# Attention with stored weight parts, key blocks on ScalarE, and scores issued one batch ahead

**Profiler page.** How to read it: one execution, slowest core, us unless ns; L and a number is a source line. 1 busy time by engine, 2 the same in 40 slices (tenths; PEclk the granted TensorE clock), 3 DMA queues, 4 the chain that set the end, 5 groups by cost and what they waited for, 6 DMA issues and landing times. The chain is left out here.

```text
span 3494.6 us, 43238 instructions
## 1 busy us (share of the span) xinstructions
PE 3291.5 (94%) x16777; PEld 2783.9 (80%) x16777; DVE 1781.5 (51%) x2334; ACT 761.8 (22%) x1006; POOL 726.7 (21%) x484
## 2 busy tenths in 40 slices
PE   7989897879998899999999999999999789999999
PEld 6768785658887788888888788888888667889999
DVE  2766667513422455555555655555555494333222
ACT  2323232221100422222212421222221222320000
POOL 3423343204200311111112511111111362000000
PEclk9989998889999899999999799999999789999999
DMA  3314232267321522222223632222322323343332
GB/s 130 98 45 135 70 106 61 86 224 243 126 94 60 150 68 73 68 68 67 72 68 91 174 77 68 68 74 68 77 68 67 120 95 94 97 157 97 121 109 73
DMA packets 249767, 340.92 MB, mean 98 GB/s; under 512 B 71476, under 2 KB 168884, under 8 KB 247092
## 3 DMA queue, kind: packets, MB, share of 16 engines
q1 hardware_dynamic: 245524, 315.68, 30.9%
q0 software_dynamic: 4128, 23.60, 2.2%
HBM read 305.37 MB, written 57.44 MB: 104 GB/s over the span
## 5 line engine op out<-in xcount | busy, mean ns | idle before, releaser
L1417 DVE TENSOR_TENSOR swiglu_y_acc<-swiglu_y_acc,swiglu_d_ps 128x512 f32<-128x512 f32 x704 | 479.1, 686 | 571.9 <-PE swiglu_d_ps L1524 548.5
L1522 PE MATMUL swiglu_gu_ps<-swiglu_xh,swiglu_wts 128*128 128x512 f32 (+1 forms) x1504 | 572.4, 383 | 27.0 <-DVE swiglu_xl L1399 26.7
L1524 PE MATMUL swiglu_gu_ps<-swiglu_xh,swiglu_wts 128*128 128x512 f32 (+1 forms) x1504 | 566.4, 379 | 0.0
L1523 PE MATMUL swiglu_gu_ps<-swiglu_xl,swiglu_wts 128*128 128x512 f32 (+1 forms) x1504 | 566.2, 378 | 0.0
L1189 POOL TENSOR_TENSOR swiglu_wts<-swiglu_raws,swiglu_wts 32x1024 fp32r<-32x1024 f32 x88 | 216.7, 2463 | 1081.7 <-ACT swiglu_wts L1263 1081.7
L1522 PEld LDWEIGHTS swiglu_gu_ps<-swiglu_xh,swiglu_wts 128*128 128x128 f32 (+1 forms) x1504 | 279.8, 186 | 79.7 <-DVE swiglu_xl L1399 16.3
L1524 PEld LDWEIGHTS swiglu_gu_ps<-swiglu_xh,swiglu_wts 128*128 128x128 f32 (+1 forms) x1504 | 279.9, 186 | 57.5
L1523 PEld LDWEIGHTS swiglu_gu_ps<-swiglu_xl,swiglu_wts 128*128 128x128 f32 (+1 forms) x1504 | 280.3, 186 | 50.7 <-issue 0.2
L305 POOL TENSOR_TENSOR attn_wl<-attn_wr,attn_wh 128x1024 fp32r<-128x1024 f32 x80 | 194.4, 2433 | 458.8 <-ACT attn_wh L343 458.8
L1522 PE MATMUL swiglu_d_ps<-swiglu_ph,swiglu_wts 128*128 128x512 f32 x672 | 270.4, 402 | 7.1 <-DVE swiglu_y_acc L1417 7.1
L1524 PE MATMUL swiglu_d_ps<-swiglu_ph,swiglu_wts 128*128 128x512 f32 x672 | 263.3, 392 | 0.0
(11 more groups left out here) (372 smaller groups left out, 6333.0 us busy)
## 6 DMA issues: line engine op xcount, KB each, us to landing
swiglu_raws<-in_WguT SPq DMA_DIRECT2D x86, 512.0 KB, 4.0
attn_wr<-in_attn_w SPq DMA_DIRECT2D x80, 512.0 KB, 3.8
swiglu_raws<-own_lora_b SPq DMA_DIRECT2D x264, 128.0 KB, 4.0
conv_toep<-krev SPq DMA_DIRECT2D x32, 1024.0 KB, 5.6
swiglu_raws<-in_WdT SPq DMA_DIRECT2D x44, 512.0 KB, 3.7
moe_x<-own_x SPq DMA_DIRECT2D x8, 2048.0 KB, 12.1
own_lora_b<-in_lora POOLq DMA_DIRECT2D x32, 352.0 KB, 3.0
attn_x_tok<-in_x SPq DMA_DIRECT2D x8, 1024.0 KB, 6.8
```

The costliest lines, as they stand in the source:

```text
L1417: tt(y, y, d_ps[:, bank, :], ALU.add).then_inc(added, 1)
L1522: mm(out, wh, rh, start=start, stop=False)
L1523: mm(out, wh, rl, start=False, stop=False)
L1524: return mm(out, wl, rh, start=False, stop=stop)
```

**Starting point.**

| quantity | value |
|---|---|
| median of three runs | 3493.25 us (3489.05 to 3494.21) |
| the profiled execution, its own time | 3496.19 us |
| its span | 3494.6 us |
| its mean granted TensorE clock | 0.962 |
| PE busy | 3291.5 us (94%) |
| DVE, ACT, POOL busy | 1781.5, 761.8, 726.7 us |
| ACT high parts of weights (L343) | 80 of 1044 ns |
| POOL low parts of weights (L305) | 80 of 2433 ns |
| weight blocks loaded in attention | 80 of 512 KB |
| end of the attention stage | about 725 us |

**Computes.**

```python
w = weights[subjects]                              # _L0_cond_ref: one 64x64 matrix a batch
x_mixed = jnp.einsum('bct,bcd->bdt', x, w)
# _L0_attn_ref(x_mixed, Wq, Wk, Wv, Wo): 32 heads of 32, 8 key/value heads
q, k = _apply_rope(q, cos, sin), _apply_rope(k, cos, sin)
k_h, v_h = jnp.repeat(k, 4, axis=1), jnp.repeat(v, 4, axis=1)
scores = jnp.einsum('bhqd,bhkd->bhqk', q, k_h) / math.sqrt(32)
attn = jax.nn.softmax(jnp.where(causal, finfo.min, scores), axis=-1)
ctx = jnp.einsum('bhqk,bhkd->bhqd', attn, v_h)
out = ctx @ Wo
...
x = x + _L0_attn_ref(_L0_cond_ref(x, itok_B_0_30, L0_cond_weights), Wq, Wk, Wv, Wo)
x = x + _L0_ffn_ref(_L0_cond2_ref(x, ...), ...)
x = x + _L1_attn_ref(_L1_cond_ref(x, ...), ...)
x = x + _L1_ffn_ref(_L1_cond2_ref(x, ...), ...)
```

**Change tried.** One list, `order`, now holds every step of every engine. In it "s" is a batch's scores and the first half of its softmax (`shift`), "e" the exponent, "p" the second half (`normalise`), "t" the transpose and "pv" the product with values. Inside a turn the order is t(u-1), s(u+1), pv(u-1), e(u+1), p(u). Group 0 splits its weights as before and stores both parts to DRAM; groups 1 to 3 load both parts (`fresh` is group 0). The blocks of keys are four copies of ScalarE into a zeroed tile. The first eight mixing matrices are issued from three queues, the later ones from GpSimd. `prob`, `top` and `den` have three buffers in place of two. The table "headblk" is gone.

```diff
+    def turn(u, *fills):
+        work = [("t", u - 1), ("s", u + 1), ("pv", u - 1), ("e", u + 1), ("p", u)]
+        for f in fills:
+            work += f
+        return work
+
+    order = mix(0, 0, KC) + qkv(0, 0, 12)
+    order += [("s", 0), ("e", 0)] + qkv(1, 0, 1) + [("s", 1), ("e", 1), ("p", 0)] + qkv(1, 1, 2)
+    order += [("t", 0), ("s", 2), ("pv", 0), ("e", 2), ("p", 1)] + qkv(1, 2, 4)
+    for u in (2, 3, 4):
+        order += turn(u, qkv(1, 2 * u, 2 * u + 2))
+    order += turn(5, qkv(1, 10, 11)) + turn(6, qkv(1, 11, 12), mix(2, 0, 2)) + turn(7, mix(2, 2, 6))
+    for gr in (1, 2):
+        u = KC * gr
+        order += turn(u, mix(gr + 1, 6, KC), wo(gr - 1, 0, 3))
+        order += [("t", u), ("s", u + 2), ("e", u + 2), ("p", u + 1)] + wo(gr - 1, 3, KC) + [("pv", u)] + qkv(gr + 1, 0, 2)
+        for i in (2, 3, 4, 5):
+            order += turn(u + i, qkv(gr + 1, 2 * i - 2, 2 * i))
...
+            order += [("t", 22)] + qkv(3, 11, 12) + [("pv", 22), ("p", 23), ("t", 23), ("s", 24), ("pv", 23), ("e", 24), ("s", 25), ("e", 25), ("p", 24)]
+            order += wo(2, 0, 1)
+    for u in range(25, BATCH - 1):
+        order += turn(u, wo(2, u - 24, u - 23))
+    order += [("t", 30)] + wo(2, 7, 8) + [("pv", 30), ("p", 31), ("t", 31), ("pv", 31)] + wo(3, 0, KC)
...
             def load_w(n):
-                kind, gr, j = WEIGHT[n]
-                sp.dma_start(wr[:, n % NW, :, :], g["attn_w"][j + (12 if kind == "wo" else 0)]).then_inc(w_in[n % NW], 16)
+                if fresh(n):
+                    sp.dma_start(wr[:, n % NW, :, :], g["attn_w"][place(n)]).then_inc(w_in[n % NW], 16)
+                else:
+                    sp.dma_start(wh[:, n % NW, :, :].bitcast(F32), g["dram"]["attn_wh"][place(n)].rearrange("p (k n) -> p k n", n=P)).then_inc(w_in[n % NW], 16)
+                    sp.dma_start(wl[:, n % NW, :, :].bitcast(F32), g["dram"]["attn_wl"][place(n)].rearrange("p (k n) -> p k n", n=P)).then_inc(w_in[n % NW], 16)
...
             for n, w in enumerate(WEIGHT):
                 sp.wait_ge(pj_full, BANK[w] + 1)
+                if n + 1 < len(WEIGHT) and fresh(n + 1):
+                    store_w(n + 1)
+                if fresh(n):
+                    sp.wait_ge(w_st[n % NW], 32 * sum(fresh(m) for m in range(n % NW, n + 1, NW)))
                 if n + NW < len(WEIGHT):
                     load_w(n + NW)
...
         def _(pool):
+            mix_in_place(pool, 0, (6, 7), mix_in_p)
+            for w in order:
+                if w in (("qkv", 0, 1), ("s", 1), ("s", 11)):
+                    gr = {("qkv", 0, 1): 1, ("s", 1): 2, ("s", 11): 3}[w]
+                    pool.wait_ge(pj_full, BANK["mix", gr - 1, C - 1] + 1)
+                    mix_in_place(pool, gr, range(GU), mix_in_p)
+                if w in WAT and WAT[w] + 2 < len(WEIGHT) and fresh(WAT[w] + 2):
+                    low_w(WAT[w] + 2)
...
         def _(act):
+            def block_keys(u):
+                gr, b = u // GU, u % GU
+                act.wait_ge(rope_done, roped(gr, 1))
+                if u >= 3:
+                    act.wait_ge(s_full, 2 * (u - 2))
+                for i in range(GRP):
+                    rows = slice(HD * i, HD * i + HD)
+                    ins = nc.scalar.copy(kblk[rows, u % 3, :, i, :], kT[rows, gr % 2, :, b * SEQ:(b + 1) * SEQ])
+                ins.then_inc(k_blocked, 1)
...
+            mix_in_place(act, 0, (3, 4, 5), mix_in)
```

More of the change, by code:

```diff
@@ L41 @@
 _at = 0
-for _name, _w in (("ident", P), ("flip", P), ("causal", SEQ), ("headblk", GRP), ("cos", SEQ), ("sin", SEQ),
+for _name, _w in (("ident", P), ("flip", P), ("causal", SEQ), ("cos", SEQ), ("sin", SEQ),
                   ("iota8", E), ("rank8", E), ("iota64", CLUST), ("own2", 8), ("own4", 16), ("half", 4)):
@@ L60, in constants @@
     put("causal", np.where(t_[None, :] <= p[:, None] % SEQ, 0.0, -1e30))
-    put("headblk", p[:, None] // HD == np.arange(GRP)[None, :])
     inv = (1.0 / np.float32(500000.0) ** (np.arange(0, HD, 2, dtype=np.float32) / np.float32(HD))).astype(np.float32)
@@ L117, in attention_order @@
 def attention_order():
[L122 to L149, removed]
-        else:
[L151 to L165, removed]
@@ L166, in attention_order, with mix, qkv, wo @@
-    return start, turns, [("wo", NTB - 1, j) for j in range(KC)]
+    def mix(gr, a, b):
+        return [("mix", gr, f) for f in range(a, b)] if gr < NTB else []
+    def qkv(gr, a, b):
+        work = []
+        for j in range(a, b):
+            work.append(("qkv", gr, j))
+            if gr == 0 and j >= 4:
+                work.append(("mix", 1, j - 4))
+            if j in (5, 7):
+                work.append(("v", gr, (j - 5) // 2))
+        return work
+    def wo(gr, a, b):
+        return [("wo", gr, j) for j in range(a, b)]
@@ new lines, in attention_order @@
+    for gr in (1, 2):
[4 more added lines that the diff above has]
+            order += turn(u + i, qkv(gr + 1, 2 * i - 2, 2 * i))
+        if gr == 1:
+            order += turn(u + 6, qkv(2, 10, 12), mix(3, 0, 2)) + turn(u + 7, mix(3, 2, 6))
+        else:
+            order += turn(u + 6, qkv(3, 10, 11))
+            order += [("t", 22)] + qkv(3, 11, 12) + [("pv", 22), ("p", 23), ("t", 23), ("s", 24), ("pv", 23), ("e", 24), ("s", 25), ("e", 25), ("p", 24)]
+            order += wo(2, 0, 1)
@@ L169, in stage_attention @@
+    for u in range(25, BATCH - 1):
+        order += turn(u, wo(2, u - 24, u - 23))
+    order += [("t", 30)] + wo(2, 7, 8) + [("pv", 30), ("p", 31), ("t", 31), ("pv", 31)] + wo(3, 0, KC)
+    return order
 def stage_attention(nc, g):
@@ L179, in stage_attention @@
         TT = TB // P
-        start, turns, end = attention_order()
+        order = attention_order()
         mix_id = sb("mix_id", [1, BATCH], I32)
@@ L192, in stage_attention @@
         vblk = sb("vblk", [P, 2, GU, 4, 2 * HD])
-        prob = sb("prob", [P, 2, 4 * GRP, SEQ])
+        prob = sb("prob", [P, 3, 4 * GRP, SEQ])
         probT = sb("probT", [P, 2, 2, TB])
-        top = sb("top", [P, 2, 4 * GRP])
-        den = sb("den", [P, 2, 4 * GRP])
+        top = sb("top", [P, 3, 4 * GRP])
+        den = sb("den", [P, 3, 4 * GRP])
         rot = sb("rot", [P, 2, TB])
@@ L202, in stage_attention @@
         pv_ps = ps("pv_ps", [P, TB])
-        const_in = sem("const_in"); id_in = sem("id_in"); x_in = [sem(f"x_in{k}") for k in range(2)]; mix_in = sem("mix_in")
+        const_in = sem("const_in"); id_in = sem("id_in"); x_in = [sem(f"x_in{k}") for k in range(2)]; mix_in = sem("mix_in"); mix_in_p = nc.alloc_semaphore("attn_mix_in_p")
         w_in = [sem(f"w_in{k}") for k in range(NW)]; r_in = [sem(f"r_in{k}") for k in range(NR)]; x1_st = [sem(f"x1_st{k}") for k in range(NR)]
@@ L208, in stage_attention @@
         t_full = sem("t_full"); t_out = sem("t_out"); pv_full = sem("pv_full"); ctx_hi = sem("ctx_hi"); ctx_lo = sem("ctx_lo"); x1_done = sem("x1_done")
-        chain = sem("a_chain")
+        chain = sem("a_chain"); w_st = [sem(f"w_st{k}") for k in range(NW)]
+        for name in ("attn_wh", "attn_wl"):
+            g["dram"][name] = nc.dram_tensor(f"own_{name}", (20, P, D), F32, kind="Internal").ap()
         block = ctx.enter_context(nc.Block())
[L213 to L216, removed]
         BANK = {w: n for n, w in enumerate([w for w in order if w[0] in ("mix", "qkv", "wo")])}
@@ L244, in wo_at, with fresh, made, loaded @@
             return C * w[1] + w[2]
+        def fresh(n):
+            return WEIGHT[n][1] == 0
+        FRESH = [n for n in range(len(WEIGHT)) if fresh(n)]
+        def made(n):
+            return FRESH.index(n) + 1
+        def loaded(n):
+            return sum(16 if fresh(m) else 32 for m in range(n % NW, n + 1, NW))
+        def place(n):
+            return WEIGHT[n][2] + (12 if WEIGHT[n][0] == "wo" else 0)
+        def mix_in_place(eng, gr, batches, done):
+            for b in batches:
+                h = b % 2
+                m = eng.value_load(mix_id[0:1, GU * gr + b:GU * gr + b + 1], min_val=0, max_val=31)
+                eng.dma_start(mix[h * SEQ:(h + 1) * SEQ, b // 2, h * SEQ:(h + 1) * SEQ],
+                              g["mix_w"][bass.ds(m, 1), :, :].rearrange("a c d -> (a c) d")).then_inc(done, 16)
         @block.sync
@@ L250, in load_x, with store_w @@
                 sp.dma_start(x_tok[:, :, cols], g["x2d"][gr * TB:(gr + 1) * TB, cols].rearrange("(a p) d -> p a d", p=P)).then_inc(x_in[half], 16)
[L252 to L257, removed]
-            def load_w(n):
-                kind, gr, j = WEIGHT[n]
-                sp.dma_start(wr[:, n % NW, :, :], g["attn_w"][j + (12 if kind == "wo" else 0)]).then_inc(w_in[n % NW], 16)
+            def load_w(n):
+                if fresh(n):
[3 more added lines that the diff above has]
+                    sp.dma_start(wl[:, n % NW, :, :].bitcast(F32), g["dram"]["attn_wl"][place(n)].rearrange("p (k n) -> p k n", n=P)).then_inc(w_in[n % NW], 16)
+            def store_w(n):
+                sp.wait_ge(w_lo, made(n))
```

(135 more changed lines are left out.)

**Predicted.** TensorE was taken to bound the kernel where the change acts, through idling, a lowered clock and a late start. The sum was 3493 - 38 - 9 - 4 - 15 + 6 = 3433 us, range 3395 to 3475 us.

**Outcome.** The kernel now needs 1.4% less time.

| | before | after |
|---|---|---|
| median | 3493.73 us (4 runs, 3489.05 to 3502.15) | 3444.97 us (4 runs, 3444.34 to 3447.83) |
| ratio to before, 95% interval | | 0.9859 (0.984 to 0.9879) |
| profiled execution, and its span | 3496.19, 3494.6 us | 3444.34, 3442.6 us |
| mean granted clock | 0.962 | 0.971 |
| first load of `x1` by the next stage | 731.6 us | 682.5 us |

The kernel became 49 us faster, 1.4%. The first load of `x1` marks the end of the attention stage; it comes 49.1 us earlier, of the 52.0 us between the two spans, so nearly the whole gain lies inside the stage. Of it 32.5 us is idle time of PE and 16.6 us is PE's busy time for the same 3008 recorded matmuls; the granted clock over the stage rose from 0.94 to 0.97.

A forecast was written before the change was run, and what follows sets the result against it.

The forecast's parts named there:

- The batch ahead gives about 38 of the 44.5 us back: TensorE's wait for the last softmax step: scores issued a batch ahead would win back about 38 of 44.5 us.
- GpSimd loses work, worth nothing by itself: GpSimd loses key blocks and 60 of 80 low parts; it does not bound, so this alone gains nothing.
- the slow multiplication may fall to 1225 ns: VectorE's last softmax step, if slowed by GpSimd's work, falls from 2799 ns, saving 50 us of VectorE, mostly hidden.
- The waits at the change of groups: TensorE's waits for the low part of the mixed tokens: reordered group changes would return 9 of 11.6 us.
- The start, 4 us expected: TensorE's wait for the mixing matrices, 14.5 us: issuing them from three queues would give 4 us.
- The clock, 15 us expected: TensorE's lowered clock after idling, 16 us lost in three stretches: fewer waits would give back about 15 us.
- Stores and doubled loads, 6 us expected: 20 MB of stores and 30 MB more loads, with group 0's stores and GpSimd's issuing, would cost TensorE 6 us.
- the path to 3500 us by late loads: Stores and loads in one in-order queue delay 80 projections by 0.9 us each, 72 us in all; slower had chance 0.09.

**Why the prediction hit the time and missed the cause.**

The kernel was forecast at 3433 us, in a range of 3395 to 3475 us, and took 3444.97 us. The size and the direction were right; the cause was not. That the time came so near is in part luck: the largest term, 38 us, was put down to a step that turned out to be worth little here, and another mechanism brought a gain of like size.

**The main cause.** In the kernel before, ScalarE rounded a weight block right after a batch's exponent. GpSimd then subtracted the low part, reading two tiles for 2.3 us. For 30 of the 32 batches it began ahead of VectorE's last softmax multiplication, as a rule by 0.56 us; in the other two turns VectorE was first, and its multiplication took 1.22 us. In the 30 the multiplication stood until GpSimd was done, so it took 2.9 us in place of 1.2, and TensorE waited for it. The change ended this hold-up, and that was worth 26 to 28 us in the two pairs of kernels that isolate it:

- The changed kernel with the old order and the old splitting took 3449.2 us. Its four copies of ScalarE for the key blocks stand between exponent and rounding, which delays the rounding by 1.2 us, and the multiplication comes first. With only those four copies moved behind the rounding it took 3476.9 us: 27.7 us slower, multiplication back at 2681 ns, wait from 25.0 back to 44.2 us.
- The kernel before, with four idle copies added at that place and nothing else, took 3468.2 us: 26.1 us faster than 3494.25, multiplication at 1225 ns, wait at 24.7 us.

In the second pair the attention stage became 26.0 us shorter, 17.0 us of PE's idle time and 9.0 us of its busy time.

The changed kernel ends the hold-up more than once. It loads the weights of groups 1 to 3 ready-made, so GpSimd makes low parts for group 0 alone: the last one starts at 266.1 us, and only two of the 32 multiplications have one near, 1.3 us behind their start. The place of the four copies ends the hold-up too, with all 80 splits in use (1276 ns in the old order). The new order may do so by itself, but barely: the one low part that met a multiplication in it without key copies in between came 0.06 us too late to hold it up. No kernel had the stored weights alone or the new order alone, so the 26 to 28 us cannot be given to one part of the change; by these runs a part that ends the hold-up earns them, and only the first to do so.

**"The batch ahead gives about 38 of the 44.5 us back": this step failed.** The wait fell by 30.0 us (to 14.5), but with the old order put back into the changed kernel it was 17.4 us, and the kernel took 3441.8 us, no slower than the 3445.0 us of the changed one. With every group split as before, the new order took the wait from 25.0 to 16.7 us. So in place of 38 us it was worth 2.9 us of the wait with the weights stored and 8.3 us without: scores a batch ahead shorten a wait that was by then short. What the order gives while the multiplication is still held up was not run. The new order also has waits of its own: 5.1 us ahead of one batch's scores, 5.0 us for the probabilities nearby, and 8.3 us in place of 2.8 us ahead of transposes for ScalarE's copies of the values.

**"GpSimd loses work, worth nothing by itself; the slow multiplication may fall to 1225 ns, but most of that is hidden once the batch is ahead": the fact was seen, its weight was not.** The multiplication did fall to 1225 ns. But it fell in the kernel with all 80 splits still on GpSimd and the old order (1276 ns). With the splits kept, what counted was not how much GpSimd did but when it began. In the old order much of VectorE's extra 1.6 us a batch lay on TensorE's path: 45 us more of VectorE's time (85.8 against 40.8 us) cost the kernel 27.7 us. The prediction had the row with 2799 beside 1225 ns and suspected GpSimd, but did not look at what ran at that moment. One turn of the timeline would have shown it.

**The waits at the change of groups, 9 of 11.6 us expected.** They fell by 4.0 us, to 7.6; with the old order they were 11.9 us. This small part does belong to the order.

**The start, 4 us expected.** The wait for the mixing matrices fell from 14.5 to 11.4 us and the first projection began at 22.60 in place of 28.10 us, 5.5 us earlier.

**The clock, 15 us expected.** PE was busy for 16.6 us less in the stage for the same matmuls. The clock comes back with shorter waits, whoever shortened them: in the kernel with idle copies PE's busy time fell by 9.0 us (631.71 to 622.71), and with old order and old splitting put back it was still 14.5 us below the kernel before (617.21).

**Stores and doubled loads, 6 us expected.** Without them, but with the new order, the kernel took 3441.5 us against 3445.0; its runs, 3436.4 to 3451.4 us, enclose those of the changed kernel, so the difference is not clear of the spread. In the two profiled executions the attention stage ended 3.9 us sooner without them (678.6 against 682.5 us). While group 0 stores its parts, TensorE waits 3.6 us for a low part, until 48.2 us, a wait that the kernel without stores lacks. In the old order the kernel with stored weights even had the lower median: 3441.8 us with them, 3449.2 us without. No slower later load appeared in the waits, so the path to 3500 us by late loads did not come about.

**What the two big parts were worth.** With both put back the kernel took 3449.2 us (3448.4 to 3451.3). The order alone brings it to 3441.5 (3436.4 to 3451.4), the stored weights alone to 3441.8 (3441.7 to 3449.6), both together to 3445.0. By the medians each gives 7 or 8 us and both together 4, but the runs overlap, and only the small size of all three is sure.

**What stays open.** From the kernel before to the one with the old order, the old splitting and the copies behind the rounding, 17.4 us were gained (3494.25 to 3476.88). In the stage, TensorE's idle time fell by 10.7 us and its busy time by 6.8 us. The start has 5.3 us (first projection at 22.76 in place of 28.10 us). The waits name more: one of 2.9 us for a low part in group 0 is gone. Before, SyncE spent 9.65 us, from 35.96 us on, issuing the second eight mixing matrices, and the next weight block was issued only at 45.66 us; with these matrices on GpSimd it was issued at 33.95 us. So part of the gain beyond the start fits the queues as well. The wait for key blocks was 0.6 us in all. No kernel had the queues, the key blocks off GpSimd or the third buffer alone, so this split is read from waits and not shown by a run.

**What to carry to other kernels.**

When one of two equal instructions takes more than twice as long as its twin, look at what the other engines do in that instant, in one turn of the timeline, before the sum of waits is given to the schedule. Where VectorE multiplies two SBUF tiles on the critical path and GpSimd reads SBUF, order the producers so that VectorE starts first; a delay of a microsecond on a third engine can be worth more than moving the work. And undo the parts of a change one by one, then together: here each of the two large parts could be left out with no measurable loss, because another part also ended the hold-up, and only a kernel in which nothing else ended it showed what that was worth.

**What the runs showed of the hardware.**

- VectorE's two-input operation and GpSimd's did not share time, they queued: 2.86 us with GpSimd 0.56 us ahead, 1.22 us with VectorE ahead, and then GpSimd's took 2.77 in place of 2.34 us. The lead can be very small: with GpSimd 0.08 us ahead VectorE's took 3.34 us (at 567.26 us of the kernel before), and with VectorE 0.06 us ahead GpSimd's took 3.42 us. VectorE's reductions of the same 128x1024 tile had 1210 or 1220 ns in all kernels.
- Useless copies of 37 us in all on ScalarE made a kernel 26 us faster.
- After an idle stretch TensorE's short matmuls ran at the lower of its two levels. In the changed kernel, eight transposes behind a wait of 4.99 us took 1.97 us, and eight others behind 1.04 us took 1.09 us. The windows of the two (length, busy PE, PEld, DVE, ACT, POOL, clock, DMA share, GB/s) have a granted clock of 0.50 and 1.00, that is 1.2 and 2.4 GHz:

```profile
531.80 1.97 PE L578 MATMUL attn_t_ps<-const,attn_prob 128*128 128x128 f32 x8 [4.99 <-DVE attn_prob L485]
...
552.34 1.09 PE L578 MATMUL attn_t_ps<-const,attn_prob 128*128 128x128 f32 x8 [1.04 <-DVE attn_prob L485]
```

```profile
531.80:533.80 2.00, 2.00 (x9) 2.00 (x10) 0.00 (x0) 0.00 (x0) 0.00 (x0) 0.50 0.00 0
...
552.30:553.50 1.20, 1.16 (x10) 1.14 (x11) 0.58 (x1) 0.03 (x1) 0.00 (x0) 1.00 0.86 208
```
